# Causal attention in another block order, its first rows handed out by two engines, its numerators turned back by narrow products

## The diff under test

The order of the blocks becomes all four quads for chunk 0, then for chunk 1, 2 and 3, so the last block is (3, 3), with 16 blocks of keys. The first rows of chunk 0 of q are issued half by SyncE and half by GpSimd; those of k for chunk 0 by GpSimd as before. The rows of chunk 1 are issued in the stage `caq` and no longer in `cap`, by SyncE (q) and GpSimd (k). The shift rows of every block are issued by SyncE instead of GpSimd, and the rows of chunks 2 and 3 go out in lots of six copies, one behind each of the first eight blocks' shift rows. The numerators are turned back by a matmul with 36 columns of the identity in place of a transpose of 128. The model `Beats` gets other constants for the diagonal and for the end of a block.

```diff
--- before.py
+++ after.py
@@ -861,7 +861,7 @@
     y = S.sb("y", [P, NT, P])
     CHUNKS = [slice(CH * c, CH * (c + 1)) for c in range(NC)]
 
-    def rows_home(engine, s, columns, signal, waits=None):
+    def rows_home(engine, s, halves, columns, signal, waits=None):
 
 
         dst = (qs, ks)[s]
@@ -870,7 +870,7 @@
                 engine.wait_ge(*waits[part])
             for n in range(6):
                 if ORDER[s][n] == part:
-                    for half in range(2):
+                    for half in halves:
                         at = HALF * half + SHIFT + D * n
                         engine.dma_start(dst[at:at + D, :, columns], parts[HALF * half:HALF * (half + 1), s, part, columns]).then_inc(signal, 16)
 
@@ -885,10 +885,9 @@
         with nc.Block() as block:
             @block.sync
             def _(sp):
-                rows_home(sp, 0, CHUNKS[0], S("rows_q0"), [(R("high0"), 1), (R("middle0"), 1), (R("low0"), 1)])
-                rows_home(sp, 0, CHUNKS[1], S("rows_q1"), [(R("high1"), 1), (R("middle1"), 1), (R("low1"), 1)])
-                sp.wait_ge(S("rows_q0"), 12 * 16)
-                sp.wait_ge(S("rows_k0"), 12 * 16)
+                rows_home(sp, 0, (0,), CHUNKS[0], S("rows_q0"), [(R("high0"), 1), (R("middle0"), 1), (R("low0"), 1)])
+                sp.wait_ge(S("rows_q0"), 6 * 16)
+                sp.wait_ge(S("rows_0"), 18 * 16)
 
             @block.gpsimd
             def _(pool):
@@ -897,8 +896,8 @@
                 pool.tensor_tensor(xv[:, :, :, :], xv[:, :, :, :],
                                    bqkv[:, 2 * P:3 * P].rearrange("p (j d) -> p j d", d=D).unsqueeze(2).to_broadcast([P, NH, NT, D]),
                                    ALU.add).then_inc(R("xv_bias"), 1)
-                rows_home(pool, 1, CHUNKS[0], S("rows_k0"), [(R("high0"), 2), (R("middle0"), 2), (R("low0"), 2)])
-                rows_home(pool, 1, CHUNKS[1], S("rows_k1"), [(R("high1"), 2), (R("middle1"), 2), (R("low1"), 2)])
+                rows_home(pool, 0, (1,), CHUNKS[0], S("rows_0"), [(R("high0"), 1), (R("middle0"), 1), (R("low0"), 1)])
+                rows_home(pool, 1, (0, 1), CHUNKS[0], S("rows_0"), [(R("high0"), 2), (R("middle0"), 2), (R("low0"), 2)])
 
             @block.tensor
             def _(pe):
@@ -1096,11 +1095,10 @@
                 for h in range(2):
                     start = max(pe + (self.SWITCH if alone else 0), lane if h == 0 else 0, room())
                     pe, alone = start, False
-                    at = job(start + w * 0.216 / CH + 0.255 + (0.11 if self.low(n) or self.cells[n][1] % TC == 0 and
-                                                              self.cells[n][1] == TC * self.blocks[b][1] else 0), 0.06 + w / 1200)
+                    at = job(start + w * 0.216 / CH + 0.255 + (0.11 if self.diagonal(n) else 0), 0.06 + w / 1200)
                     if h == 0:
                         self.pair_job.append(at)
-                lane = start + w * 0.216 / CH
+                lane = start + w * 0.216 / CH + (0.11 if self.diagonal(n) else 0)
                 begun = u
                 while u < U and unit(False):
                     pass
@@ -1138,7 +1136,7 @@
             for b in list(pending_finish):
                 start = max(pe, lane, os_done[b], room())
                 if start <= max(pe, lane) + 0.1 or j >= 2 * N:
-                    pe = lane = start + 0.5
+                    pe = lane = start + 0.3
                     alone = True
                     self.finish_job[b] = job(start + 0.7, 0.25)
                     pending_finish.remove(b)
@@ -1153,6 +1151,10 @@
         b, i, k, a = self.units[u]
         return min(CH, (TC * self.blocks[b][1] + i + 1) * P - k * CH)
 
+    def diagonal(self, n):
+        b, k = self.cells[n]
+        return k >= TC * self.blocks[b][1]
+
     def low(self, n):
         b, k = self.cells[n]
         return max(0, k - TC * self.blocks[b][1]) * P
@@ -1170,8 +1172,7 @@
     QUADS, VW, HALF = 4, P // HEADS, P // 2
     USED = D + 1
     ident, identb, mhalf = G["ident"], G["identb"], G["mhalf"]
-    order = [(q, 0) for q in range(3)] + [(q, 1) for q in range(3)] + [(q, 2) for q in range(3)] + [(q, 3) for q in range(QUADS)] \
-        + [(QUADS - 1, c) for c in (2, 1, 0)]
+    order = [(q, c) for c in range(NC) for q in range(QUADS)]
     T_ = Beats(order)
     blocks, cells, units = T_.blocks, T_.cells, T_.units
     N, NU = len(cells), len(units)
@@ -1194,9 +1195,20 @@
         with nc.Block() as block:
             @block.sync
             def _(sp):
-                for c in (2, 3):
-                    rows_home(sp, 0, CHUNKS[c], C(f"rows_q{c}"))
-                    rows_home(sp, 1, CHUNKS[c], C(f"rows_k{c}"))
+                def shift_rows(b):
+                    q, c = blocks[b]
+                    sp.wait_ge(S("rows3"), b + 1)
+                    for h in range(HEADS):
+                        at = HALF * (h % 2)
+                        sp.dma_start(qs[at:at + 3, 2 * q + h // 2, c * CH:(c + 1) * CH],
+                                     rows3[b % 2][3 * TC * h:3 * TC * (h + 1), :]).then_inc(S(f"shift{b % 4}"), 16)
+
+                lots = [(c, s, half) for c in (2, 3) for s in range(2) for half in range(2)]
+                rows_home(sp, 0, (0, 1), CHUNKS[1], C("rows_q1"))
+                for b in range(len(blocks)):
+                    shift_rows(b)
+                    for c, s, half in lots[b:b + 1]:
+                        rows_home(sp, s, (half,), CHUNKS[c], C(f"rows{c}"))
 
             @block.tensor
             def _(pe):
@@ -1205,8 +1217,11 @@
                     q, c = blocks[b]
                     t = TC * c + i
                     if u == first_of_chunk[c]:
-                        pe.wait_ge(C(f"rows_q{c}"), 12 * 16)
-                        pe.wait_ge(C(f"rows_k{c}"), 12 * 16)
+                        if c == 1:
+                            pe.wait_ge(C("rows_q1"), 12 * 16)
+                            pe.wait_ge(C("rows_k1"), 12 * 16)
+                        elif c > 1:
+                            pe.wait_ge(C(f"rows{c}"), 24 * 16)
                     if u >= UNITS:
                         pe.wait_ge(S("max"), u - UNITS + 1)
                     width = T_.width(u)
@@ -1234,7 +1249,7 @@
                     if n == T_.first_cell[b] and a == 0:
                         pe.wait_ge(S(f"shift{b % 4}"), 16 * HEADS * (b // 4 + 1))
                     lo = T_.low(n)
-                    diagonal = k >= TC * c
+                    diagonal = T_.diagonal(n)
                     for h in range(2):
                         job = T_.pair_job[j] + h
                         room(job)
@@ -1275,8 +1290,9 @@
                     pe.wait_ge(S("os"), b + 1)
                     room(T_.finish_job[b])
                     for i in range(TC):
-                        mm = nc.tensor.transpose(s2[T_.finish_job[b] % RING][:, i * P:(i + 1) * P], os_[b % 2][:, i * P:(i + 1) * P],
-                                                 ident[:, :])
+                        mm = nc.tensor.matmul(s2[T_.finish_job[b] % RING][:, i * HEADS * USED:(i + 1) * HEADS * USED],
+                                              os_[b % 2][:, i * P:(i + 1) * P],
+                                              ident[:, :].rearrange("p (h v) -> p h v", h=HEADS)[:, :, 0:USED], start=True, stop=True)
                     mm.then_inc(S("filled"), 1)
 
                 first_of_chunk = [min(u for u in range(NU) if blocks[units[u][0]][1] == c) for c in range(NC)]
@@ -1329,7 +1345,7 @@
                     if b >= 2:
                         act.wait_ge(S("y"), b - 1)
                     nc.scalar.activation(sums[b % 2][:, :, :, :],
-                                         s2[T_.finish_job[b] % RING][:, :].rearrange("p (i h v) -> p i h v", i=TC, h=HEADS)[:, :, :, 0:USED],
+                                         s2[T_.finish_job[b] % RING][:, 0:TC * HEADS * USED].rearrange("p (i h v) -> p i h v", i=TC, h=HEADS),
                                          ACT.Copy).then_inc(S("emptied"), 1)
 
                 def numerators_before(job):
@@ -1355,7 +1371,6 @@
             @block.gpsimd
             def _(pool):
                 def split(b):
-                    q, c = blocks[b]
                     o = InOrder(pool, S, b, {"split": 3})
                     pool.wait_ge(S("negm"), b + 1)
                     if b >= 2:
@@ -1365,12 +1380,6 @@
                     o(pool.tensor_tensor(rest, negm[b % 2][:, :, :], nm3[b % 2][:, :, 0, :], ALU.subtract), "split")
                     o(pool.tensor_copy(nm3[b % 2][:, :, 1, :], rest), "split")
                     o(pool.tensor_tensor(nm3[b % 2][:, :, 2, :], rest, nm3[b % 2][:, :, 1, :], ALU.subtract), "nm3")
-                    pool.wait_ge(S("rows3"), b + 1)
-                    for h in range(HEADS):
-                        at = HALF * (h % 2)
-                        pool.dma_start(qs[at:at + 3, 2 * q + h // 2, c * CH:(c + 1) * CH],
```

(3 more changed lines are left out.)

## The computation

```python
q, k, v = split(layernorm(x) @ Wqkv + bqkv)       # 2048 x 128 each, 16 heads of 8
att = softmax(mask_causal(q @ k.T / sqrt(8)))     # 16 x 2048 x 2048
x = x + (att @ v) @ Wproj + bproj
```

## Where the time went without the edit

| what | value |
|---|---|
| median of three runs | 1517.58 us (1517.44 to 1523.75) |
| the profiled execution, its own time | 1514.66 us |
| its span on the slowest core | 1512.8 us |
| PE busy | 1230.2 us, 81% |
| DVE busy | 998.0 us, 66% |
| ACT busy | 621.5 us, 41% |
| POOL busy | 416.7 us, 28% |
| first and last score product of the stage `caq` | 587.7 and 1004.8 us |

### Profiler output for the unedited kernel

The page is one execution under the profiler, slowest core; times in us unless marked ns, Lnnn a source line. Parts: engine busy times, 40 slices in busy tenths (PEclk is TensorE's granted clock), DMA queues, the critical chain, the costliest instruction groups (busy, mean ns, idle before and its releaser), DMA issues. The chain is left out here.

```text
span 1512.8 us, 30851 instructions; the slowest of 8 cores (1502.7 to 1512.8 us)
## 1 busy us (share of the span) xinstructions
PE 1230.2 (81%) x12590; PEld 700.5 (46%) x12590; DVE 998.0 (66%) x1745; ACT 621.5 (41%) x1216; POOL 416.7 (28%) x416
## 2 busy tenths in 40 slices
PE   3787385999996872889999999966895898999984
PEld 1232154998884541333333333325574443555543
DVE  3899637767755363689988886516753864777733
ACT  1111234000002260567888888842772003445433
POOL 1755505312102042332221111220001560344440
PEclk9898687999985875899999999976997999999996
DMA  4000100000000425200000000003001000000001
GB/s 129 0 0 0 30 0 16 4 3 3 4 2 25 55 42 83 45 3 2 2 3 2 2 2 2 2 2 116 1 1 32 26 27 0 1 2 2 1 1 43
DMA packets 20397, 27.11 MB, mean 18 GB/s; under 512 B 6880, under 2 KB 15904, under 8 KB 19744
## 3 DMA queue, kind: packets, MB, share of 16 engines
q1 hardware_dynamic: 17056, 23.34, 6.6%
q0 software_dynamic: 3200, 1.79, 0.7%
HBM read 16.38 MB, written 0.13 MB: 11 GB/s over the span
## 5 line engine op out<-in xcount | busy, mean ns | idle before, releaser
L1400 DVE TENSOR_REDUCE caq_most<-caq_s 128x2 f32<-128x1024 f32 (+3 forms) x320 | 320.5, 1060 | 72.2 <-PE caq_s L1216 41.5
L1310 ACT ACTIVATE caq_pt<-caq_s 128x512 f32<-128x512 f32 (+3 forms) x640 | 299.7, 535 | 81.5 <-PE caq_s L1249 55.4
L1264 PE MATMUL caq_pv<-caq_pt,ca_vh 128*9 128x256 f32 (+2 forms) x2176 | 171.2, 387 | 0.6 <-ACT caq_pt L1310 0.5
L1241 PE MATMUL caq_s<-ca_qs,ca_ks 64*128 64x512 bf16 (+3 forms) x640 | 138.7, 355 | 18.3 <-ACT caq_pt L1310 8.8
L1216 PE MATMUL caq_s<-ca_ks,ca_qs 64*128 64x512 bf16 (+3 forms) x640 | 121.1, 366 | 29.6 <-PEq L40 22.5
L2248 POOL TENSOR_TENSOR ahead_room<-ahead_room 128x512 f32<-128x512 f32 x56 | 77.6, 1385 | 141.5 <-ACT ahead_room L2227 141.5
L2256 DVE TENSOR_REDUCE bas_most<-bas_s 128x2 f32<-128x1024 f32 x64 | 77.8, 1223 | 39.1 <-PE bas_s L2111 39.1
L2227 ACT ACTIVATE ahead_room<-bas_s 128x1024 f32<-128x1024 f32 x64 | 65.6, 1025 | 89.0 <-PE bas_s L2129 89.0
L1216 PEld LDWEIGHTS caq_s<-ca_ks,ca_qs 64*128 64x128 bf16 x640 | 32.1, 95 | 125.5 <-DVE caq_most L1400 66.2
L1378 POOL TENSOR_TENSOR caq_rden<-caq_sums,caq_minus 128x16 f32<-128x16 f32 x16 | 46.8, 2926 | 152.3 <-ACT caq_sums L1331 152.3
L1241 PEld LDWEIGHTS caq_s<-ca_qs,ca_ks 64*128 64x128 bf16 x640 | 48.3, 94 | 78.3 <-ACT caq_pt L1310 59.2
(11 more groups left out here) (412 smaller groups left out, 2514.8 us busy)
## 6 DMA issues: line engine op xcount, KB each, us to landing
ca_qs<-ca_parts SPq DMA_DIRECT2D x48, 64.0 KB
bak_w<-in_ba_w SPq DMA_DIRECT2D x8, 320.0 KB, 2.9
ca_ks<-ca_parts POOLq DMA_DIRECT2D x24, 64.0 KB, 5.9
ca_ks<-ca_parts SPq DMA_DIRECT2D x24, 64.0 KB
m_up<-in_moe_up SPq DMA_DIRECT2D x2, 640.0 KB, 5.8
m_down<-in_moe_down SPq DMA_DIRECT2D x2, 640.0 KB
la_cos<-in_la_cos SPq DMA_DIRECT2D x1, 1024.0 KB, 9.0
la_sin<-in_la_sin SPq DMA_DIRECT2D x1, 1024.0 KB, 11.2
```

The source lines that it names most:

```text
L1241: mm = nc.tensor.matmul(s2[job % RING][:, lo:CH], ks[half(h), 2 * q + a, k * P:(k + 1) * P], qs[half(h), 2 * q + a, c * CH + lo:(c + 1) * ...
L1264: mm = nc.tensor.matmul(pv[h * VW:h * VW + USED, lo:hi], vh[:, k, HEADS * q + h, :], pt[n % SLOTS][:, h, lo:hi], start=k == 0 and lo == 0, ...
L1310: nc.scalar.activation(pt[n % SLOTS][:, 2 * a + h, lo:CH], s2[job % RING][:, lo:CH], ACT.Exp, scale=scale).then_inc(S("emptied"), 1)
L1400: nc.vector.tensor_reduce(most[b % 2][:, 2 * a:2 * a + 2, i, k:k + 1], s1[u % UNITS][:, :, 0:T_.width(u)], AX.X, ALU.max).then_inc(S("max" ...
```

## Measured

The edit saved 1.7% of the run time.

The kernel takes 1493.2 us (median of four runs, 1489.77 to 1494.65) where the kernel before takes 1517.51 us on the same chip. The ratio is 0.9831, 95% interval 0.9805 to 0.9856, or about 25 us faster. That is outside the forecast range of 1497 to 1515 us, and more than twice the forecast gain of 11 us. The median span of the eight cores fell from 1509.1 to 1481.2 us. In some executions the cores of one die ran at a lower granted clock and took some per cent longer; the ratios leave these out, the medians of all runs do not.

The account below looks back on a forecast made before the run. TensorE was taken to set the attention's pace once filled, after a wait to start. 1517.6 - 13 (start) - 4 (products) + 5 (last block) + 1 (shift rows) gave about 1506.5 us; predicted 1506 us, range 1497 to 1515.

Parts of the forecast that it names:

- The start: Start of the attention stage: 24 copies (1.57 MB) fewer before the barrier, about 14 us less traffic, stage some 13 us earlier.
- the barrier as waiting for all queues to empty: Barrier before the attention's score products: read as coming free when the queues are drained; SyncE's wait there was 9.0 us.
- the strongest rival: Stage start: barrier's 9.0 us a fixed cost, start's gain given back, long tail on top; about 1522 us, no separate chance.
- The numerators' products: Block ends: 64 transposes of 273 ns become 36-column products bounded by 141 ns loads; up to 8 us saved, 4 counted.
- The long last block: End of attention: ScalarE paces 16 blocks of keys, about 32 us against TensorE's 25 to 30; costs about 5 us.
- a rival in which four short blocks stall on the writing of their shift rows: Front of the attention: part of the strongest rival, four short blocks stall on shift chains; about 1522 us in all.
- The shift rows: Start of the attention: shift rows from SyncE queue behind row copies; 1 us lost at the start, little afterwards.

## Afterwards

### Why the prediction was wrong

The prediction was 1506 us, 11 us faster. It had the direction right and the size wrong by more than a factor of two: the start was sized too low, the narrow products cost time where it counted a saving, the last block lost nothing where it counted a loss, and the order of the blocks was given no gain at all. The main cause of the gain is the earlier start of the attention's block stage: with the 24 row copies of chunk 1 issued behind the barrier and nothing else changed, the kernel took 1502.68 us against 1516.3 us, 13.5 us of the 25.6 us that the ratio of 0.9831 gives. The second is the order of the blocks: with the old order put back into the kernel after, 14.6 us are lost. With the shift rows issued by GpSimd again 6.8 us are lost, and with transposes put back for the 36-column products 4.9 us are gained. These add up to 30 us. Each ratio is known to some 3 or 4 us either way, and the old order halts TensorE in the new kernel at a place where the kernel before did not, so the parts need not add up to 25.6.

**The start, forecast as 13 us from 14 us less traffic.** The mechanism was roughly right, the size low: the first score product came 18.0 us sooner. What was mis-sized is the rate. The forecast took 107 to 120 GB/s from two full stretches; with the 24 copies moved alone, the last data of the row copies passed 17.8 us sooner after the first projection (33.4 us against 51.2, medians of the cores, to half a us), and 1.57 MB in 17.8 us is 88 GB/s. The kernel before moved 89 GB/s on the mean of 552 to 606 us. The forecast also read the barrier as waiting for all queues to empty. It waited for GpSimd's copies alone: with that wait left out and all 48 copies still ahead, the stretch to the first score product fell by 10.5 us, the kernel took 1505.2 us, and products ran while the DMA engines were 0.55 busy. That the reading still served is luck in part: both queues share the DMA engines and ran dry within 2 to 3 us of each other. The rest, about 7 us, came from the rows of chunk 0 no longer sharing the DMA engines with those of chunk 1. The alternative named as the strongest rival, that the 9.0 us at the barrier were a fixed cost, fell with the same run (0.2 us were left) and with the copies moved alone (0.5 us).

**The numerators' products, forecast as 4 us saved.** This step had the wrong sign. It took the weight loads of 141 ns as the bound and one instruction for one product of 36 columns. The trace has two instructions for each such float32 product, 128 in place of 64 transposes, each 279 ns long with loads of 192 ns. With transposes put back into the kernel after it took 1479.12 us against 1508.94 us for the kernel before beside it, a ratio of 0.9799 against 0.9831. The stretch between first and last score product by keys fell from 390.4 to 383.5 us (medians; on every core it lay below all of the kernel after), the whole attention from 460.4 to 455.6 us. So the products cost between 4.8 and 6.9 us. By the Trainium skill, "FP8 and Floating Point Precision", section "TensorE Precision Notes", a true float32 product takes four passes through the array, of high and low parts; the trace shows the work split over two instructions for each product and does not show the passes.

**The long last block, forecast as 5 us lost.** It lost nothing. The forecast gave ScalarE about 32 us for the block, with every one of its 64 exponentials at most 0.54 us, and TensorE 25 to 30 us. From the last maxima to the last score product by keys ScalarE is busy 40.7 of 46.7 us and TensorE 45.5 us (idle 1.2 us), medians of the cores. The two engines were priced in different ways, and the loss lay in that difference. ScalarE was priced by the mean length of one exponential, 0.54 us, which counts twice where neighbours overlap, and this mean was taken for the longest, which it is not (0.60 us at full width). By busy time its 299.7 us over 160 blocks of keys are 1.9 us for each, no more than the 1.9 us that the forecast worked out for TensorE. And TensorE's side was too low: the forecast went below those 1.9 us with no row for it, and left out the products that mask the diagonal. The kernel before, one form to a line:

```profile
L1310 ACT ACTIVATE caq_pt<-caq_s 128x512 f32<-128x512 f32 x448 | 237.3, 600 | 43.1 <-PE caq_s L1241 19.6 <-PE caq_s L1249 18.7
...
L1249 PE MATMUL caq_s<-ca_tables,identb 64*128 64x128 bf16 x256 | 35.0, 224 | 0.0
L1249 PE MATMUL caq_s<-ca_tables 64*128 64x128 bf16 x256 | 34.9, 224 | 0.0
```

These are 69.9 us over the 64 diagonal blocks of keys, of which the last block has four: about 4 us.

**Nothing was forecast for the order at the front**, except as a rival in which four short blocks stall on the writing of their shift rows. This is the largest term that was left out. The opposite happened. Over the first 100 us after the first score product by keys TensorE is idle 15.2 us before and 7.1 us after; with the old order in the new kernel it is 13.0 us. With three short blocks in front of the new kernel, TensorE halted about 3 of 8 us some 30 us in, its granted clock fell from 1.00 to 0.50, and it went on at 1.2 GHz for 17 to 24 us: on three of eight cores with the old order, on seven of eight with only the fourth short block moved to the end (1497.16 us, 12.4 us slower by the ratios). The halt is a wait of 2.6 us, on all eight cores of both runs, for GpSimd to split the next block's maxima: the division of an earlier block, 2.9 and 0.4 us long, stood ahead of the split. With four short blocks in front the halts are shorter, the longest wait for a split there 1.3 us, and seven of eight cores stay at 2.4 GHz there; the one that does not has the longest stretch, 394.0 us against 389.6 to 391.3 us. The long falls agree with the Trainium skill, "TensorE: Matmul & The Clock Gate", section "HAM oscillation — how this bites in real kernels": a wait inside a loop of products lets the clock fall, and the work behind the wait starts at half rate. Not every such wait did so here: on five of the eight cores with the old order the same 2.6 us had no long fall behind them. That the halt costs the time was not tested by removing the division alone, only by the order. The kernel before has the old order without this halt (1.3 us there too). In its place TensorE waited 4.0 to 4.5 us on six of its cores for one block's shift rows to land beside the 48 row copies of the later chunks, and 0.5 us or less in the kernel after, which hands them out in lots of six. What the lots give was not measured alone, so how much of the 25.6 us is the order's own stays open. How much of the 14.6 us is idle time and how much clock is also known only roughly: 6 us more idle in the first 100 us, the rest clock, a later first score product by keys (2.9 us, seen with the new order too) and the slowest core.

**The shift rows, forecast as 1 us lost at the start.** The run of the kernel after fits it (0.8 us), but by luck: in three other runs whose start is the same, with SyncE issuing, about 3.5 us were lost there against the kernel before. Left out was that GpSimd's copies seem to be paid for a second time when the stage ends: between the last division and the next stage's first product lie 7.0 us after 64 copies by GpSimd, 2.9 us after 12, and 8.0 us with the shift rows back on GpSimd (76 copies). That gave 4.1 us. That it is the same wait as at the other barrier is not shown: at this one it was not taken away by itself, and no copy was under way.

### What to carry to other kernels

Before counting what a stage's compute waits for, look at what each engine must finish when the stage closes: copies issued by GpSimd for later use held a barrier for 9 us, and the profile named another engine. Issue what only the next stage needs behind the barrier; moving the copies behind it brought the first score product 17.2 us forward, taking away only the wait at the barrier 10.5 us, since the copies still shared the DMA engines. Price two engines that race for the same block in the same way, both by busy time of every form. Look at what stands ahead of a short instruction in its engine's program: a division on GpSimd in front of a split stopped TensorE for 2.6 us. In a pipeline that TensorE paces, a halt of a few us costs more than itself when the clock falls behind it, so look at the granted clock in short stretches after every change of order, on all cores. A float32 product with few columns is not a cheap replacement for a transpose: here it doubled the instructions and cost 5 to 7 us over 64 of them.

### What the runs showed of the hardware that was not expected

- A 128x36 float32 product takes two TensorE instructions of 279 ns each, with two loads of 192 ns; a 128x128 float32 transpose takes one of 273 ns with a load of 141 ns.
- Between the last instruction of a stage and the first of the next lie 2.9, 7.0 and 8.0 us when GpSimd issued 12, 64 and 76 copies in the stage: 0.08 us for each copy between these counts, paid at the end with no DMA traffic (0 GB/s from 1005 to 1014 us in the kernel before).
- A shift row copy takes a median of 1.7 us from issue to landing from GpSimd (before) and 3.9 us from SyncE (after), and yet the chain through SyncE was not the slower one over the stage: with GpSimd issuing in the new kernel the landing took up to 8.0 us.
- Beside 24 row copies the first block's chain is not steady between executions: from the first shift row's issue by SyncE to the first score product by keys it was 7.4 to 8.2 us on the eight cores of the kernel after and 9.8 to 10.9 us in three runs with the same start (9.3 to 9.7 us with GpSimd issuing).
- Cores that run the same program fell to the half clock at different places, and stretches differed by up to 10 us (398.8 to 408.7 us with the old order), where with the transposes and no such long fall all eight agreed within 0.7 us.
